# Normalising of rows moved to ScalarE, padding fill moved one stage later, half of the weight folding moved behind the first step

**Profile.** The page is one execution under the profiler, slowest core; times in us unless marked ns, Lnnn a source line. Parts: engine busy times, 40 slices in busy tenths (PEclk is TensorE's granted clock), DMA queues, the critical chain, the costliest instruction groups (busy, mean ns, idle before and its releaser), DMA issues.

```text
span 3309.1 us, 40974 instructions
## 1 busy us (share of the span) xinstructions
PE 2191.6 (66%) x13719; PEld 1374.3 (42%) x13719; DVE 1954.3 (59%) x5104; ACT 1105.5 (33%) x2021; POOL 1079.2 (33%) x1152
## 2 busy tenths in 40 slices
PE   0558988888636880038787878666667777412994
PEld 0445744444434660014444444344444444311663
DVE  6875478777732442025555555699988888640444
ACT  0333434344303330025555555322223344211441
POOL 8823122323266660000000000022233423375553
PEclk9878999999858995569898989788889999656997
DMA  4419200000011119960000000000000000111335
GB/s 136 134 57 183 36 17 9 17 9 9 3 40 40 39 39 189 200 109 0 13 1 13 1 1 1 0 1 0 1 13 14 8 14 8 60 52 55 82 81 183
DMA packets 213971, 154.49 MB, mean 47 GB/s; under 512 B 31523, under 2 KB 189928, under 8 KB 213763
## 3 DMA queue, kind: packets, MB, share of 16 engines
q1 hardware_dynamic: 181696, 103.71, 15.6%
q0 software_dynamic: 15456, 35.36, 3.2%
q10 hardware_dynamic: 16614, 12.80, 1.3%
HBM read 66.14 MB, written 86.45 MB: 46 GB/s over the span
## 4 chain that ended last, share of the span: by engine, by line
PE 38%; DVE 31%; POOL 10%; issue 6%; DMA 6%; SPq 5%; ACT 4%; ACTq 1%; POOLq 0%; DVEq 0%
SPq L1181 4%; DVE arena L345 4%; DVE arena L1064 4%; PE ps L2190 4%; POOL disp L2146 4%; DVE arena L1057 3%; PE ps L1480 2%; PE ps L1481 2%; DVE arena L925 2%; PE ps L1930 2%; POOL arena L1041 2%; DVE stats L301 2%; PE ps L1469 2%; PE ps L2210 2%; PE ps L779 2%
## 5 line engine op out<-in xcount | busy, mean ns | idle before, releaser
L345 DVE TENSOR_SCALAR arena<-x_res,mv,rs 128x128 f32<-128x128 f32 x512 | 195.1, 459 | 75.9 <-DMA disp<-arena 44.1
L358 PE MATMUL ps<-cst,arena 128*128 128x128 f32 x448 | 80.3, 339 | 206.0 <-DVE arena L345 105.6
L1502 POOL TENSOR_TENSOR arena<-arena 128x512 f32<-128x512 f32 x16 | 16.2, 1038 | 599.3 <-DVE arena L1619 402.1
L1064 DVE TENSOR_REDUCE arena<-arena 128x8 f32<-128x512 f32 x256 | 162.3, 675 | 66.7 <-ACT arena L1016 65.1
L1041 POOL TENSOR_TENSOR arena<-arena 128x512 f32<-128x512 f32 x64 | 90.8, 1419 | 334.8 <-DVE arena L1067 334.8
L1432 PE MATMUL ps<-arena,cst 128*128 128x512 f32 x32 | 24.1, 921 | 230.6 <-POOL arena L1502 205.0
L2153 POOL DMA_INDIRECT ydst<-arena x136 | 132.0, 971 | 108.3 <-DVE arena L2369 86.0
L1999 POOL TENSOR_TENSOR arena<-arena 128x256 f32<-128x256 f32 x128 | 82.1, 662 | 251.2 <-DVE arena L1067 251.2
L358 PEld LDWEIGHTS ps<-cst,arena 128*128 128x128 f32 x448 | 66.0, 177 | 218.6 <-issue 117.2
L2378 DVE TENSOR_TENSOR arena<-ps,arena 128x512 f32<-128x512 f32 x68 | 47.0, 692 | 184.5 <-ACT arena L2262 184.5
L932 PE MATMUL ps<-arena 128*32 128x64 f32 x4096 | 111.0, 235 | 67.9 <-POOL arena L1999 63.4
(11 more groups left out here) (357 smaller groups left out, 6271.4 us busy)
## 6 DMA issues: line engine op xcount, KB each, us to landing
disp<-blank SPq DMA_DIRECT2D x6, 8450.0 KB, 89.9
arena<-disp SPq DMA_DIRECT2D x204, 65.0 KB, 1.8
arena<-ctxT SPq DMA_DIRECT2D x48, 256.0 KB, 2.6
arena<-ydst SPq DMA_DIRECT2D x32, 256.0 KB, 5.2
arena<-in_upw POOLq DMA_DIRECT2D x9, 512.0 KB, 4.4
arena<-in_dnw POOLq DMA_DIRECT2D x9, 512.0 KB, 3.9
x_res<-in_x SPq DMA_DIRECT2D x16, 256.0 KB, 10.1
arena<-in_ctx SPq DMA_DIRECT2D x16, 256.0 KB, 4.5
```

The source lines that it names most:

```text
L345: last = dve.tensor_scalar((into or tile_of)(fl, u, t), fl.xs(i, u)[:, t * 128:(t + 1) * 128], mv[:, u, t, 0:1], rs[:, u, t:t + 1], ALU.su ...
L358: last = pe.transpose(fl.turned[u][:, t * 128:(t + 1) * 128], (source or tile_of)(fl, u, t), eye)
L1064: dve.tensor_reduce(sums(u, b), prob[u][buf].rearrange("p (h k) -> p h k", h=HP), AX, ALU.add).then_inc(bs["sum"], 1)
```

**Timings so far.**

| | before |
|---|---|
| time, median of 3 runs | 3306.23 us (3298.69 to 3308.24) |
| the profiled execution's own time | 3310.92 us |
| its span | 3309.1 us |
| busy: PE, DVE, ACT, POOL | 2191.6, 1954.3, 1105.5, 1079.2 us |
| mean granted clock of TensorE, share of full | 0.843 |
| device memory read, written | 66.14, 86.45 MB |

**Task.**

```python
def layer(x):                                   # x, ctx: 128 x 64 x 128; every layer normalises its rows twice
    m = mean(x, -1); v = var(x, -1)
    return (x - m) / sqrt(v + 1e-5)             # _layernorm
...
for l in range(4):
    x = x + tanh(g_xattn[l]) * xattn[l](layer(x), ctx, mask)
    x = x + tanh(g_ffn[l]) * ffn[l](layer(x))
# xattn: 0 linear attention with running sums, 1 sixteen heads, 2 slots with a gated recurrent cell (3 rounds), 3 sixteen heads
# ffn:   0 two butterfly-factored matrices with a gelu, 1 four experts (top 1), 2 fp4 quantised gated unit, 3 eight experts (top 2)
```

**Patch.**

`ln_norm` runs on ScalarE as `scale * x + shift`, with the reciprocal deviation as scale; the new `ln_shift` on VectorE makes `shift = -mean * rstd`, one small instruction for two chunks. Each call of `ln_norm` on ScalarE stands a step ahead of its use (in l2f, half a step). The four transfers of padding move from the end of l1f's SyncE program to a new one for l2f. `fold_weights` is what was the second half of the folding, now called after the main part of step 0 of l0x. The calls in l0x, l1x, l2x, l3x and l3f that are left out are of the same form as those shown.

```diff
@@ -333,17 +334,28 @@
                     pool.wait_ge(ln["mv"], s.before + fl.V(i, z_))
+                    if s.before or i:
+                        pool.wait_ge(ln["xt"], s.before + (fl.V(i, z_) - fl.depth if i else 0))
                     pool.tensor_scalar(rs[:, a_:z_ + 1, :], mv[:, a_:z_ + 1, :, 1], 1e-5, None, ALU.add).then_inc(ln["plus"], 1)
...
-        def ln_norm(dve, s, i, fl, us=None, into=None):
+        def ln_shift(dve, s, i, fl, us=None):
+            us = us or fl.us
+            for pair in (us[0:2], us[2:4]):
+                if pair:
+                    a_, z_ = pair[0], pair[-1]
+                    dve.wait_ge(ln["rstd"], s.before + fl.V(i, z_))
+                    dve.scalar_tensor_tensor(shift[:, a_:z_ + 1, :], mv[:, a_:z_ + 1, :, 0], -1.0, rs[:, a_:z_ + 1, :], ALU.mult, ALU.mult)\
+                       .then_inc(ln["shift"], 2)
+        def ln_norm(act, s, i, fl, us=None, into=None):
             for u in us or fl.us:
-                dve.wait_ge(ln["rstd"], s.before + fl.V(i, u | 1))
+                act.wait_ge(ln["shift"], s.before + fl.V(i, u | 1))
                 for t in range(NT):
-                    last = dve.tensor_scalar((into or tile_of)(fl, u, t), fl.xs(i, u)[:, t * 128:(t + 1) * 128],
-                                             mv[:, u, t, 0:1], rs[:, u, t:t + 1], ALU.subtract, ALU.mult)
+                    last = act.activation((into or tile_of)(fl, u, t), fl.xs(i, u)[:, t * 128:(t + 1) * 128], ACT.Identity,
+                                          bias=shift[:, u, t:t + 1], scale=rs[:, u, t:t + 1])
                 last.then_inc(ln["xt"], 1)
@@ -478,6 +490,13 @@
                 link(dve.tensor_tensor(fcol("kb%d" % p), c_("bk3"), pm, ALU.mult))
+        def fold_weights(dve):
+            def link(ins):
+                dve_steps[0] += 1
+                ins.then_inc(W["dvestep"], 1)
+                dve.wait_ge(W["dvestep"], dve_steps[0])
             dve.wait_ge(W["w"], loads["w"])
@@ -657,6 +677,8 @@
                         act.activation(rk[u], rk[u], ACT.Exp, scale=-1.0).then_inc(s0["rk"], 1)
+                if i + 1 < STEPS4:
+                    ln_norm(act, s0, i + 1, four)
             for u in U4:
@@ -665,10 +687,10 @@
                 ln_stats(dve, s0, i, four)
-                ln_norm(dve, s0, i, four)
...
             front(0)
+            ln_shift(dve, s0, 0, four)
             for i in range(0, STEPS4):
@@ -697,8 +719,11 @@
                         dve.scalar_tensor_tensor(eq[u], PA[u][:], 0.0, eq[u], ALU.max, ALU.add).then_inc(s0["qq"], 1)
+                if i == 0:
+                    fold_weights(dve)
                 if i + 1 < STEPS4:
                     front(i + 1)
+                    ln_shift(dve, s0, i + 1, four)
                 for pair in PAIRS:
@@ -791,24 +817,27 @@
                                .then_inc(s1["g"], 1)
+                if i + 1 < STEPS4:
+                    ln_norm(act, s1, i + 1, four)
...
             after(pool, s0)
+            ln_rstd_pool(pool, s1, 0, four)
             pool.wait_ge(W["folded"], 1)
             for i in range(STEPS4):
-                ln_rstd_pool(pool, s1, i, four)
+                if i + 1 < STEPS4:
+                    ln_rstd_pool(pool, s1, i + 1, four)
                 add_row(pool, s1, i, four, R_B0, lambda u: pool.wait_ge(ln["xt"], N4(s1, i, u)))
...
             after(dve, s0)
+            ln_stats(dve, s1, 0, four)
+            ln_shift(dve, s1, 0, four)
             l0f_prep_dve(dve)
-            ln_stats(dve, s1, 0, four)
-            ln_norm(dve, s1, 0, four)
             for i in range(STEPS4):
...
                     ln_stats(dve, s1, i + 1, four)
-                    dve.wait_ge(ln["tr"], N4(s1, i, 3))
-                    ln_norm(dve, s1, i + 1, four)
+                    ln_shift(dve, s1, i + 1, four)
                 for u in U4:
@@ -1030,8 +1060,8 @@
                         exponentials(b + 1)
-                    if b == 4 and i + 1 < STEPS:
-                        ln_rstd(act, s2, i + 1, two)
+                    if b in (4, 6) and i + 1 < STEPS:
+                        (ln_rstd if b == 4 else ln_norm)(act, s2, i + 1, two)
                 mha_output_act(act, s2, b2, i)
@@ -1069,7 +1099,7 @@
             ln_stats(dve, s2, 0, two)
-            ln_norm(dve, s2, 0, two)
+            ln_shift(dve, s2, 0, two)
             for i in range(0, STEPS):
@@ -1175,10 +1205,6 @@
                   .then_inc(y_in1[n % 4], 16)
-            n = ROWS // 128 // PREFILL
-            blanks = disp.rearrange("(n p) f -> p n f", p=128)
-            for k in range(PREFILL):
-                sp.dma_start(blanks[:, k * n:(k + 1) * n, :], blank[:].unsqueeze(1).to_broadcast([128, n, ROW])).then_inc(padded, 16)
@@ -1246,8 +1272,13 @@
             after(act, s2)
+            ln_norm(act, s3, 0, four, into=row_tile(0))
             for i in range(STEPS4):
                 ln_keep(act, s3, i, four)
+                if i + 1 < STEPS4:
+                    if i >= 1:
+                        act.wait_ge(routed1[1 - i % 2], 16 * 4 * NT * ((i + 1) // 2))
+                    ln_norm(act, s3, i + 1, four, into=row_tile(i + 1))
@@ -1326,9 +1357,11 @@
             ln_stats(dve, s3, 0, four)
-            ln_norm(dve, s3, 0, four, into=row_tile(0))
+            ln_shift(dve, s3, 0, four)
             for i in range(STEPS4):
                 b = i % 2
+                if i >= 2:
+                    dve.wait_ge(routed1[b], 16 * 4 * NT * (i // 2))
                 dve.tensor_copy(rowb1[b][:, :, 128].bitcast(I32), late1_("dest")[:, n16 * i:n16 * i + n16].bitcast(I32))
@@ -1341,9 +1374,7 @@
                 if i + 1 < STEPS4:
-                    if i >= 1:
-                        dve.wait_ge(routed1[1 - b], 16 * 4 * NT * ((i + 1) // 2))
-                    ln_norm(dve, s3, i + 1, four, into=row_tile(i + 1))
+                    ln_shift(dve, s3, i + 1, four)
                 dve.wait_ge(*n3("ranked", i + 1))
@@ -1504,8 +1535,8 @@
             for i in range(1, STEPS4):
+                ln_rstd_pool(pool, s4, i, four)
                 squares(i)
-                ln_rstd_pool(pool, s4, i, four)
@@ -1563,6 +1596,8 @@
                             act.activation(hn[u], rg[u], ACT.Tanh, bias=c_("bih2")).then_inc(b4["n"], 1)
+                if i + 1 < STEPS4:
+                    ln_norm(act, s4, i + 1, four)
@@ -1613,6 +1648,8 @@
                             last.then_inc(b4["at"], 1)
+                    if it and i + 1 < STEPS4:
+                        (ln_stats if it == 1 else ln_shift)(dve, s4, i + 1, four)
                     for u in U4:
@@ -1638,9 +1675,6 @@
                             dve.tensor_tensor(slots[u], slots[u], hn[u], ALU.add).then_inc(b4["new"], 1)
-                if i + 1 < STEPS4:
-                    ln_stats(dve, s4, i + 1, four)
-                    ln_norm(dve, s4, i + 1, four)
                 for u in U4:
@@ -1721,6 +1755,13 @@
+        def l2f_sp(sp):
+            after(sp, s4)
+            n = ROWS // 128 // PREFILL
+            blanks = disp.rearrange("(n p) f -> p n f", p=128)
+            for k in range(PREFILL):
+                sp.dma_start(blanks[:, k * n:(k + 1) * n, :], blank[:].unsqueeze(1).to_broadcast([128, n, ROW])).then_inc(padded, 16)
         def l2f_pool(pool):
@@ -1835,6 +1876,9 @@
             def step(i):
+                if i is FIRST:
+                    ln_norm(act, s5, i, four, us=A)
+                ln_norm(act, s5, i, four, us=Z)
                 if i is not FIRST:
@@ -1842,6 +1886,8 @@
                 hidden(i, A)
+                if i is not LAST:
+                    ln_norm(act, s5, i + 1, four, us=A)
@@ -1871,12 +1917,16 @@
                     ln_stats(dve, s5, i, four, us=A)
-                    ln_norm(dve, s5, i, four, us=A)
+                    ln_shift(dve, s5, i, four, us=A)
                 ln_stats(dve, s5, i, four, us=Z)
-                quant_x(i, A)
+                def shift_z(after_step):
+                    if after_step == 0:
+                        ln_shift(dve, s5, i, four, us=Z)
+                quant_x(i, A, shift_z)
                 if i is not FIRST:
                     add(i - 1, Z)
-                ln_norm(dve, s5, i, four, us=Z)
@@ -1887,14 +1937,14 @@
                         add(i, A)
+                    if after_step == 3 and i is not LAST:
+                        ln_shift(dve, s5, i + 1, four, us=A)
...
                 quant_h(i, Z, result_of_a)
-                if i is not LAST:
-                    ln_norm(dve, s5, i + 1, four, us=A)
@@ -2036,7 +2087,7 @@
                     if b in (3, 5) and i + 1 < STEPS:
-                        (ln_stats if b == 3 else ln_norm)(dve, s6, i + 1, two)
+                        (ln_stats if b == 3 else ln_shift)(dve, s6, i + 1, two)
                 mha_output_dve(dve, s6, i, 3)
@@ -2397,7 +2451,7 @@
         def _(sp):
-            for program in (l0x_sp, l0f_sp, l1x_sp, l1f_sp, l2x_sp, l3x_sp, l3f_sp)[:(0, 1, 2, 3, 4, 5, 5, 6, 7)[NSTAGE]]:
```

(29 more changed lines are left out.)

**Predicted.** It took the kernel as bound by SyncE's padding between l1f and l2x and elsewhere often by VectorE, normalising holding about 130 us: 3306 - 170 - 70 - 8 = 3058 us; likeliest 3055 us, range 2995 to 3115.

**After the run.** New time over old: 0.9353, so faster.

The changed kernel takes 3092.54 us (median of 4 runs, 3082.73 to 3095.04) against 3305.47 us (median of 4, one more than above): 0.9353 of the time before, 95% interval 0.9328 to 0.9378, 213 us less. Forecast were 3055 us, within 2995 to 3115.

What follows compares the result with a forecast made beforehand.

Steps and rivals of the forecast that it cites:

- the padding: Between l1f and l2x: without it ahead, the context loads start near 1268 us, l2x near 1275 instead of 1446; gain about 170 us.
- l2f would carry the fill for nothing: In l2f, DMA engines idle: the 180 us fill fits into a stage of some 290 us, nothing charged.
- strongest way to the other side: Fill slows l2f or outlasts it, giving 180 us back, and ScalarE's order costs 100 us over VectorE's saving; near 3330 us.
- trouble from ScalarE's program order: ScalarE, working in program order, puts normalising behind late waits, at 100 us over what VectorE frees.
- 70 us back of the 130 us that normalising held on the chain: Normalising moved from VectorE to ScalarE: of about 130 us on the chain, some 70 come back.
- 8 us for the folding: Folding of weights only moves; its overlap may give 8 us.
- The price of a tile on ScalarE: Normalising: ScalarE, a third busy, does a tile in about 0.28 us against VectorE's 0.46, a step ahead.
- All of it in the quantised stage and in l0x: In l2f and l0x all the normalising time on the chain comes back, within the 70 us expected overall.
- Less in the head stages: In the head stages less normalising time comes back, as ScalarE and GpSimd share the chain; no separate size given.

**Why the prediction was right about the padding and too high on the rest.**

**The main cause: SyncE no longer issues the padding ahead of l2x's context loads.** It was forecast as 170 us and measured as 174: the wait between l1f and l2x fell from 178.4 to 4.7 us. With the padding alone put back into the changed kernel the time was 3265.2 us against 3092.5, and that difference, 173 us, is four fifths of the 213 us measured. With the padding alone moved the kernel took 3132.3 us against 3333.1 before on the same chip, 201 us less: there the fill takes 205 us instead of 180, and the wait was 4.8 us without it.

**That l2f would carry the fill for nothing** was right too. With the padding alone moved l2f lasted 315.4 us (315.5 before); with the padding put back into the changed kernel it was the changed kernel's 325.9 us. The fill takes 180 to 205 us and the stage, taken for some 290 us long, had 315 to hold it. The forecast's strongest way to the other side, a fill that slows l2f, did not happen, though 173 to 201 GB/s of it run beside VectorE. Its other half, trouble from ScalarE's program order, did happen, in small. The forecast's time for that way, near 3330 us, does not follow from its terms: 180 us of the fill given back and normalising 100 us over what VectorE frees make about 3410 us.

**The term that failed: 70 us back of the 130 us that normalising held on the chain, plus 8 us for the folding.** By stages of the traces it was 42 us in all. Four of its steps missed.

- *The price of a tile on ScalarE.* The forecast took 0.28 us from a copy out of the matmul accumulator with neither bias nor scale column. The normalising has both and takes 0.483 us. The 0.46 us that stood for VectorE was a mean that hid the stages: 0.72 us in l0x, 0.59 in l2f and 0.52 in l0f, but 0.34 in l1f and l2x and 0.36 to 0.40 in l1x, l3x and l3f. So an instruction got shorter in three stages only, and 41% longer where it had taken 0.34 us. Instructions of one engine overlap (512 times 0.483 us is 247 us), and by busy time all 512 tiles take ScalarE 201.6 us, where they took VectorE 195.1: the move saved no work, and it could pay only where ScalarE did it off the chain. The Trainium skill, in *ScalarE: Activation LUTs*, section "What ACT_TABLE_LOAD costs", gives 186 ns + 0.833 ns per element with immediate scale and bias and about 93 ns more for each column operand. For 128 elements an estimate from these figures is 293 ns without columns and 479 ns with two. The trace agrees with 281 and 483 ns.
- *"All of it in the quantised stage and in l0x."* In l0x 20 us came back of some 36 us that normalising held on the chain there (20.7% of 175 us). l2f got 10.4 us longer although VectorE is 31 us less busy in it (282.4 to 251.3 us). ScalarE, in program order, stood before the shifts (61 us in eight waits; the three long ones, 14.8 us each, were for the second pair of chunks) with its copies of the step before's hidden rows behind it in the program; TensorE then waited 20 us for those copies, and VectorE's additions 33 instead of 10 us for TensorE. With ScalarE's copies called ahead of the second pair's normalising l2f took 305.5 us and the kernel 3070.6 us. Even then 10 us are gained of some 27 that normalising held on the chain there. VectorE's wait for GpSimd's reciprocal deviations before the shift, 14 us where it had been 2, accounts for part of what is missing by the trace; no kernel without that wait was tried.
- *"Less in the head stages"* was no gain that shows. With normalising on VectorE again in both, l1x and l3x took 489.3 and 393.3 us against 484.2 and 396.8: 882.6 and 881.0 us together. The chain there passes through every engine in turn; the piece that left VectorE came back on ScalarE (20 us of l3x's chain before, 25 after, by their shares of 5.2% and 6.2%).
- *The folding, 8 us,* gave nothing: with it put back ahead of the first step the kernel took 3091.3 us, and l0x ended at 233.8 instead of 235.9 us. VectorE's idle time ahead of its first work on the keys was 42 us with the folding in its new place and 39 us without, so the folding filled none of it, and TensorE waited 51 us after the first step where it had waited 10.

Where the 42 us come from: l0x 20 us, by the 41 us of normalising that left VectorE at its slowest (with the folding put back as before the stage was still 22 us shorter); l2x 23 us, which the forecast had not named, by the statistics' move between the iterations together with GpSimd's new order (with both back as before the stage was 26.9 us longer and the kernel took 3118.2 us); l0f 8 us; l1x 5 and l1f 4 us, neither clear of what these stages vary by between kernels; less 10 in l2f and 3 each in l3x and l3f. In l2x the normalising itself costs more than before: ScalarE's 6.2 us for sixteen tiles stand on the chain in each of the four steps, where 2.1 us of VectorE's stood at the later three. What made l0f shorter and l3f longer was not tried by itself. In l3f the turned rows wait 68 us for ScalarE's normalising, where they waited 10 us for VectorE's.

**What to carry to other kernels.**

Price work that moves to another engine by an instruction of the same form on that engine, with its operands and the memory it reads, and price it on the old engine in each stage, not by the mean. Before work goes into another engine's program, list what stands behind it there and when that is needed: one exchange of two calls was worth 20 us here. A large transfer that nobody waits for soon is better placed in a stage whose DMA row shows zeros than ahead of a load on the same queue that a stage's start waits for: here that was worth 174 us. When one change holds several moves, give each its own term: the statistics' move had none and was worth more than the normalising's in l2x.

**What the runs showed of the hardware.**

A per-partition column as bias or scale costs ScalarE about 90 ns. Three groups of the changed kernel, 128x512 out of the accumulator without a column (a copy), with bias (a logarithm), and with bias and scale (an identity), rise by 91 and 90 ns:

```profile
L1060 ACT ACTIVATE arena<-ps 128x512 f32<-128x512 f32 x128 | 75.4, 596 | 157.9 <-PE ps L1002 157.9
...
L1584 ACT ACTIVATE arena<-ps,cst 128x512 f32<-128x512 f32 x48 | 33.0, 687 | 73.1 <-PE ps L1500 72.7
...
L1053 ACT ACTIVATE arena<-ps,fold 128x512 f32<-128x512 f32 x32 | 22.3, 777 | 5.8 <-PE ps L942 5.8
```

If a column costs the same for 128 elements, two are most of the 202 ns between the 281 ns copy and the 483 ns normalising, which also reads another memory. The normalising itself keeps its price beside a busy GpSimd: 477 to 506 ns in l0x.

VectorE's old normalising did not. In l0x, while GpSimd ran the butterflies, the kernel before shows it at 719 ns on the mean, against a median of 342 ns over the kernel:

```profile
L345 DVE TENSOR_SCALAR arena<-x_res,mv,rs 128x128 f32<-128x128 f32 x64 | 41.2, 719 | 0.0
```

The Trainium skill says in *GPSIMD Engine Reference*, section "Key points", that GpSimd shares its interfaces to SBUF (the on-chip memory) with VectorE, and that they contend where VectorE's instruction is in a two-port mode or has two inputs there. The 719 ns fit such sharing, but no run took GpSimd's work away or shows the mode. A busy GpSimd alone is not enough: in l1f, where it is busy 226 of 383 us, much of it issuing scatters, VectorE's normalising took 342 ns on the mean and 351 at most.

The same padding transfers took 103 to 105 us from issue to landing (median) on one chip and 90 to 92 us in all other traces. The kernel before is 28 us slower on that chip (3333.1 against 3305.5 us). Kernels that hide the fill were not: the changed kernel with the folding put back took 3091.3 us there and the one with the head stages back on VectorE 3093.3 us, against 3092.5 us for the changed kernel.
